# Graph attention: target rows stored as three bfloat16 parts, and fewer waits before each gather

### What is the reference?

```python
xl = (x @ W_l).reshape(n, H, C)
xr = (x @ W_r).reshape(n, H, C)
feat = xl[src] + xr[dst]
feat = jnp.where(feat >= 0, feat, NEG_SLOPE * feat)
logits = jnp.einsum('ehc,hc->eh', feat, att)
...
out = jax.ops.segment_sum(alpha[:, :, None] * xl[src], dst, num_segments=n)
```

### What does the change do?

The projection writes each `xr` row as three bfloat16 arrays: the row rounded to bfloat16 (ScalarE), the remainder rounded (VectorE), and the remainder of that (two subtractions on GpSimd). The row in memory grows from 268 x 4 to 804 x 2 bytes. In `attend` the node one-hot matrix is bfloat16, and the pick is three bfloat16 products that add up in PSUM in place of one float32 product; the identity and the sums stay float32. A gather waits, once the ring has gone round, for `sum_done` alone, and for the indices only at the first unit of a chunk. In `prepare_edges` three semaphores are folded into one.

```diff
@@ project_nodes
+        parts = sb("xr_parts", [P, RING, PARTS, XRW], BF16)
+        rest = sb("xr_rest", [P, 2, XRW])
...
-                    sp.wait_ge(xr_full, t + 1)
+                    sp.wait_ge(low_ready, t + 1)
...
-                    sp.dma_start(k.xr_rows[bass.ds(row, P), :], xr_sb[:, s, :]).then_inc(stored[s], 16)
+                    sp.dma_start(k.xr_rows[bass.ds(row, P), :], parts[:, s].rearrange("p a w -> p (a w)")).then_inc(stored[s], 16)
...
+                def rest_of(t, s):
+                    pool.wait_ge(high_ready, t + 1)
+                    wait_past(pool, low_ready, t - 1)
+                    nc.gpsimd.tensor_tensor(rest[:, s % 2, :], xr_sb[:, s, :], parts[:, s, 0, :], ALU.subtract).then_inc(rest_ready, 1)
+
+                def low_part(t, s):
+                    pool.wait_ge(mid_ready, t + 1)
+                    pool.wait_ge(rest_ready, t + 1)
+                    nc.gpsimd.tensor_tensor(parts[:, s, 2, :], rest[:, s % 2, :], parts[:, s, 1, :], ALU.subtract).then_inc(low_ready, 1)
+
+                def step(t, s):
+                    if not isinstance(t, int) or t < NTP:
+                        both_sides(t, s)
+                    if not isinstance(t, int) or 1 <= t <= NTP:
+                        rest_of(t - 1, (s - 1) % RING)
+                    if not isinstance(t, int) or t >= 2:
+                        low_part(t - 2, (s - 2) % RING)
...
+                def mid_part(t, s):
+                    dve.wait_ge(high_ready, t + 1)
+                    nc.vector.tensor_tensor(parts[:, s, 1, :], xr_sb[:, s, :], parts[:, s, 0, :], ALU.subtract).then_inc(mid_ready, 1)
...
+                def high_part(t, s):
+                    act.wait_ge(xr_full, t + 1)
+                    nc.scalar.copy(parts[:, s, 0, :], xr_sb[:, s, :]).then_inc(high_ready, 1)
@@ attend
-        xr_w = sb("a_xr_w", [P, XR, XRW])
+        xr_w = sb("a_xr_w", [P, XR, PARTS, XRW], BF16)
...
-        hot_n = sb("a_hot_n", [P, 2, QT, P])
+        hot_n = sb("a_hot_n", [P, 2, QT, P], BF16)
...
                 def gather(c, p, h):
-                    wait_past(pool, sum_done, c * NU + (h - RING + 1))
-                    wait_past(pool, f_done, c * NU + (h - LANDS + 1))
-                    pool.wait_ge(idx_ready, c + 1)
+
+                    if isinstance(c, int) and c * NU + h < RING:
+                        wait_past(pool, f_done, c * NU + (h - LANDS + 1))
+                    else:
+                        pool.wait_ge(sum_done, c * NU + (h - RING + 1))
+                    if h == 0:
+                        pool.wait_ge(idx_ready, c + 1)
...
-                        nc.tensor.matmul(f_ps[:, g, u, 0:XRW], hot_n[:, j % 2, 2 * g + u, :], xr_w[:, h % XR, :],
-                                         start=True, stop=False)
+                        for a in range(PARTS):
+                            nc.tensor.matmul(f_ps[:, g, u, 0:XRW], hot_n[:, j % 2, 2 * g + u, :], xr_w[:, h % XR, a, :],
+                                             start=(a == 0), stop=False)
@@ graph_ffn_kernel
-    k.xr_rows = dram("xr_rows", [COLS, XRW])
+    k.xr_rows = dram("xr_rows", [COLS, PARTS * XRW], BF16)
```

More of the change, by code:

```diff
@@ L51 @@
 XRW = XW + H
+PARTS = 3
 E = 8
@@ L180, in prepare_edges @@
         padded, loaded, iotas = sem("p_padded"), sem("p_loaded"), sem("p_iotas")
-        compared, counted, patterned = sem("p_compared"), sem("p_counted"), sem("p_patterned")
-        odd_ready, slots_ready = sem("p_odd_s"), sem("p_slots_s")
+        counted, patterned = sem("p_counted"), sem("p_patterned")
+        COMPARED, SLOTTED = 3, 4
         picked = [sem("p_picked0"), sem("p_picked1")]
@@ L262, in _ @@
                 nc.gpsimd.iota(ints[:, 3 * P:3 * P + 1], [[0, 1]], base=0, channel_multiplier=1).then_inc(iotas, 1)
-                pool.wait_ge(slots_ready, 1)
+                pool.wait_ge(patterned, SLOTTED)
                 pool.wait_ge(loaded, ALL_ROWS + 32)
@@ L290, in _ @@
                 link(nc.vector.tensor_copy(cols[:, :], turn_ps[:, 0:2 * P:P]))
-                nc.vector.tensor_copy(odd[:, :], turn_ps[:, P:2 * P]).then_inc(odd_ready, 1)
+                nc.vector.tensor_copy(odd[:, :], turn_ps[:, P:2 * P]).then_inc(patterned, 1)
                 link(nc.vector.tensor_scalar(unit[:, :], k.iota_row[:, 0:SG], float(P // 2), cols[:, 0:1], ALU.mult, ALU.add))
@@ L296, in _ @@
                 nc.vector.tensor_tensor(below[:, :, :], edge[:, None, :].to_broadcast([P, Q, NT - 1]),
-                                        last_f[:, :, None].to_broadcast([P, Q, NT - 1]), ALU.is_gt).then_inc(compared, 1)
+                                        last_f[:, :, None].to_broadcast([P, Q, NT - 1]), ALU.is_gt).then_inc(patterned, 1)
                 dve.wait_ge(counted, 1)
@@ L307, in _ @@
                 link(nc.vector.tensor_scalar(tile_f[:, :], tile_f[:, :], 2.0, cols[:, 1:2], ALU.mult, ALU.add))
-                nc.vector.tensor_scalar(tile_i[:, :], tile_f[:, :], float(ETP - 1), None, ALU.min).then_inc(slots_ready, 1)
+                nc.vector.tensor_scalar(tile_i[:, :], tile_f[:, :], float(ETP - 1), None, ALU.min).then_inc(patterned, 1)
                 link(nc.vector.tensor_scalar(blk_at[:, :], blk[:, :], float(P), None, ALU.mult))
@@ L400, in _ @@
                 last.then_inc(turned, 1)
-                pe.wait_ge(odd_ready, 1)
-                pe.wait_ge(compared, 1)
+                pe.wait_ge(patterned, COMPARED)
                 nc.tensor.matmul(count_ps[:, 0:Q * (NT - 1)], odd[:, :], below[:, :, :].rearrange("p q b -> p (q b)"),
@@ L480, in project_nodes @@
         mm_done, x_ready, f_ready, g_ready, xr_full = sem("n_mm"), sem("n_x"), sem("n_f"), sem("n_g"), sem("n_xr_full")
+        high_ready, mid_ready, rest_ready, low_ready = sem("n_high"), sem("n_mid"), sem("n_rest"), sem("n_low")
         stored = [sem(f"n_stored{s}") for s in range(RING)]
@@ L507, in both_sides @@
                     nc.gpsimd.tensor_tensor(f_sb[:, s % 2, :], xl_sb[:, s, :], xr_sb[:, s, 0:XW], ALU.add).then_inc(f_ready, 1)
-                tiles(pool, NTP, RING, RING, both_sides)
+                def rest_of(t, s):
[13 more added lines that the diff above has]
+                        low_part(t - 2, (s - 2) % RING)
+                tiles(pool, NTP, RING, RING, step)
+                for t in (NTP, NTP + 1):
+                    step(t, t % RING)
             @block.vector
@@ L528, in self_logits @@
                     nc.vector.tensor_reduce(xr_sb[:, s, XW:XRW], heads_of(g_sb[:, b, :]), AX.X, ALU.add).then_inc(xr_full, 1)
+                    if not isinstance(t, int) or t >= 1:
+                        mid_part(t - 1, (s - 1) % RING)
+                def mid_part(t, s):
+                    dve.wait_ge(high_ready, t + 1)
+                    nc.vector.tensor_tensor(parts[:, s, 1, :], xr_sb[:, s, :], parts[:, s, 0, :], ALU.subtract).then_inc(mid_ready, 1)
                 for t in range(AHEAD):
@@ L548, in _ @@
                     self_logits(t, t % RING)
+                mid_part(NTP - 1, (NTP - 1) % RING)
             @block.scalar
@@ L563, in take_x @@
                     nc.scalar.copy(xr_sb[:, s, 0:XW], xr_ps[:, s % 2, 0:XW]).then_inc(x_ready, 1)
+                    if not isinstance(t, int) or t >= 1:
+                        high_part(t - 1, (s - 1) % RING)
+                def high_part(t, s):
+                    act.wait_ge(xr_full, t + 1)
+                    nc.scalar.copy(parts[:, s, 0, :], xr_sb[:, s, :]).then_inc(high_ready, 1)
                 take_zt(0, 0)
@@ L574, in _ @@
                 take_x(NTP - 1, (NTP - 1) % RING)
+                high_part(NTP - 1, (NTP - 1) % RING)
                 for s in range(RING):
@@ L806, in loads @@
                             rows = k.xr_rows.rearrange("(b p) w -> b p w", p=P)[bass.ds(blocks[g], 1)]
-                            sp.dma_start(xr_w[:, h % XR, :], rows.rearrange("o p w -> (o p) w")).then_inc(xr_in[h % XR], 16)
+                            sp.dma_start(xr_w[:, h % XR].rearrange("p a w -> p (a w)"), rows.rearrange("o p w -> (o p) w")).then_inc(xr_in[h % XR], 16)
                 loads(0, 0)
```

### What did one profiled run look like?

One profiled execution on the slowest core, in us unless ns is written; L12 is line 12 of the kernel. 1 busy time (PEld: TensorE's weight loads), 2 busy tenths in 40 slices (PEclk: granted clock), 3 DMA queues, 4 the chain that ended last, 5 costly groups with the idle time before them and its releaser, 6 DMA issues. The chain is left out here.

```text
span 2438.2 us, 46976 instructions
## 1 busy us (share of the span) xinstructions
PE 2098.4 (86%) x9585; PEld 1765.4 (72%) x9586; DVE 1587.3 (65%) x3467; ACT 1237.1 (51%) x3093; POOL 1277.6 (52%) x1265
## 2 busy tenths in 40 slices
PE   2978999999999999999999997368576399999960
PEld 1766888888888888888888885257466288888850
DVE  5756898898898898888888888944644111111104
ACT  2434677677666676676666675244432132223210
POOL 3347776676767776676677671910067422222220
PEclk9989999999999999999999999579555599999985
DMA  7557666666666666666666561520423544444429
GB/s 210 183 195 188 177 167 169 168 166 169 167 165 169 169 166 168 165 170 168 163 170 168 162 174 48 174 86 3 120 70 87 156 132 137 139 139 143 138 73 288
DMA packets 275842, 369.94 MB, mean 152 GB/s; under 512 B 52575, under 2 KB 218875, under 8 KB 275795
## 3 DMA queue, kind: packets, MB, share of 16 engines
q1 hardware_dynamic: 190267, 197.08, 27.9%
q0 software_dynamic: 63232, 152.33, 24.1%
q10 hardware_dynamic: 22296, 20.01, 2.6%
HBM read 312.82 MB, written 58.22 MB: 152 GB/s over the span
## 5 line engine op out<-in xcount | busy, mean ns | idle before, releaser
L774 POOL DMA_INDIRECT ring<-xl_rows,a_idx x928 | 917.7, 989 | 385.2 <-issue 344.7
L1079 PE MATMUL a_f_ps<-a_xr_w,a_hot_n 128*128 128x268 f32 x1856 | 577.0, 393 | 21.1 <-DMA ring<-xl_rows,a_idx 20.9
L1081 PE MATMUL a_f_ps<-ring,ident 128*128 128x264 f32 x1856 | 566.4, 387 | 0.0
L1092 PE MATMUL a_o_ps<-ring,a_hot_e 128*128 128x264 f32 x1856 | 493.9, 390 | 3.1 <-DVE acc L977 1.5
L947 DVE SCALAR_TENSOR_TENSOR a_pos<-a_f_ps,att_ext 128x528 f32<-128x528 f32 x464 | 325.7, 702 | 152.1 <-PE a_f_ps L1081 151.6
L1079 PEld LDWEIGHTS a_f_ps<-a_xr_w,a_hot_n 128*128 128x128 f32 x1856 | 345.9, 191 | 84.0 <-DVE a_ones L939 13.0
L1081 PEld LDWEIGHTS a_f_ps<-ring,ident 128*128 128x128 f32 x1856 | 353.9, 191 | 67.3
L1092 PEld LDWEIGHTS a_o_ps<-ring,a_hot_e 128*128 128x128 f32 x1856 | 344.0, 190 | 66.0 <-issue 6.9
L957 DVE TENSOR_REDUCE a_lg<-a_pos 128x8 f32<-128x528 f32 x464 | 323.4, 697 | 0.8
L965 DVE TENSOR_TENSOR ring<-ring (+1 forms) x464 | 316.3, 682 | 0.0
L841 ACT ACTIVATE a_far_e<-iota_row,a_near_rel 128x128 f32<-128x128 f32 x928 | 296.0, 391 | 1.2
(11 more groups left out here) (309 smaller groups left out, 2201.2 us busy)
## 6 DMA issues: line engine op xcount, KB each, us to landing
a_xr_w<-xr_rows SPq DMA_DIRECT2D x464, 134.0 KB, 3.0
a_rel_bc<-rel_rows SPq DMA_DIRECT2D x232, 128.0 KB
x_w<-in_L_ffn_W_dram SPq DMA_DIRECT2D x56, 512.0 KB, 3.9
ring<-xl_rows,a_idx POOLq DMA_INDIRECT x928
ring<-disp_rows SPq DMA_DIRECT2D x56, 257.0 KB, 2.7
ring<-moe_rows SPq DMA_DIRECT2D x10, 1120.0 KB
xr_rows<-xr_sb SPq DMA_DIRECT2D x50, 134.0 KB, 1.9
xl_rows<-xl_sb SPq DMA_DIRECT2D x50, 132.0 KB, 1.8
```

Of the source, the lines that this page charges most:

```text
L774: nc.gpsimd.indirect_dma_start(xl_e[:, p * T + 2 * h + u, :], None, k.xl_rows, bass.IndirectOffsetOnAxis(ap=idx[:, p, 2 * h + u:2 * h + u ...
L1079: nc.tensor.matmul(f_ps[:, g, u, 0:XRW], hot_n[:, j % 2, 2 * g + u, :], xr_w[:, h % XR, :], start=True, stop=False)
L1081: last = nc.tensor.matmul(f_ps[:, g, u, 0:XW], k.ident[:, :], xl_e[:, p * T + 2 * h + u, :], start=False, stop=True)
L1092: last = nc.tensor.matmul(o_ps[:, hh % 2, 0:XW], hot_e[:, j % 2, 2 * g + u, :], xl_e[:, pp * T + 2 * hh + u, :], start=(u == 0), stop=(u = ...
```

### How fast was the old version?

| what | value |
|---|---|
| median of 3 runs | 2441.3 us (2440.11 to 2443.7) |
| profiled execution | 2440.04 us |
| its span in the trace | 2438.2 us |
| TensorE busy | 2098.4 us (86%) |
| VectorE busy | 1587.3 us (65%) |
| ScalarE busy | 1237.1 us (51%) |
| GpSimd busy | 1277.6 us (52%) |
| DMA, mean over the span | 152 GB/s |
| load of `a_xr_w` | 464 loads, 134.0 KB each, 3.0 us from issue to landing |
| first and last gather of `xl` rows | 168.7 and 1465.9 us |

### What was predicted before the run?

TensorE was taken to bound the attention, with GpSimd close behind, and GpSimd to pace the changed projection. From 2441 us, 65 saved in the attention and 21 added by the projection gave 2397 us, range 2345 to 2455 us.

### What happened to the run time?

Run time went down by 0.75%.

The kernel takes 2423.27 us (median of 8 runs, 2420.6 to 2424.33) against 2441.04 us for the kernel before beside it. The ratio is 0.9925, with a 95% interval of 0.9914 to 0.9936: 18 us faster, where 44 us were forecast. The profiled execution has a span of 2418.8 us.

A forecast was written before the change was run, and what follows sets the result against it.

The forecast's parts named there:

- Six bfloat16 records of 0.11 us for four float32 ones of 0.22 us: Attention on TensorE: a bfloat16 record takes one cycle a column, saving 0.22 us a unit, 103 us over 464 units.
- the strongest case for the other side: Attention: bfloat16 records cost as much as float32, adding 204 us; kernel 2666 us. Chance of slower by over 0.2%: 0.16.
- A unit of the attention at 2.66 us: Attention: GpSimd and engines waiting for each other limit a unit to 2.66 us, 0.14 us less, 65 us in all.
- Fewer waits shorten GpSimd's issue time: Attention gathers: issue time of 0.39 us before each gather shrinks somewhat, perhaps 0.05 us a unit.
- The loads of the target rows grow by half and cost nothing: Attention: larger row loads were given no cost, as DMA stands at 0.64 and loads run eight units ahead.
- GpSimd's three operations need 2.34 us a block of the projection and set the pace: Projection: GpSimd replaces TensorE's pace of about 2.0 us a block, adding 0.34 us times 50, 17 us.
- 4 us for the last block's parts: End of the projection: the last block's parts add about 4 us.

### Why was the prediction right in direction and wrong in size?

The measured time, 2423 us, lay within the range of 2345 to 2455 us, but the gain was 18 us where 44 were forecast. The main cause of the small gain is GpSimd's part of the three-way split in the projection. The attention gained 74 us and the projection took 50 of them back, 46 through GpSimd's two subtractions: with these left out and the sizes of all that is stored, loaded and multiplied kept, the kernel took 2371.8 us, and the projection 109.3 us in place of 155.2. The attention came out 9 us better than forecast and what stands before it 33 us worse (54 in place of 21), so by luck the first miss hid a part of the second in the total.

- **Six bfloat16 records of 0.11 us for four float32 ones of 0.22 us, 0.22 us less in a unit: right but for a little.** They follow each other at 0.117 us, weight loads hidden, so that a unit saves 0.19 us on TensorE, 89 us over 464 units in place of 103 (0.22 times 464 is 102). That settles the strongest case for the other side, a bfloat16 record as dear as a float32 one. The Trainium skill, page "TensorE: Matmul & The Clock Gate", section "Back-to-back issue gap", gives N/2.4 + 2.5 ns as the gap of a single matmul at full clock, 114 ns for 268 columns, an estimate from the page. For a stream of weight loads and matmuls, which this is, the same section gives lower figures, 81 ns at N = 128 and 131 ns at N = 512, on a straight line between them about 99 ns at 268, an estimate too. The trace, with 117 ns, agrees with the first and not with the second.
- **A unit of the attention at 2.66 us, limited by GpSimd and by engines that wait for each other, 65 us in all: nearly right.** It took 2.65 us, and the attention gained 74.3 us. With half of the gathers left out the unit fell to 2.61 us, TensorE's own pace, and the attention to 93 us less than before, about what the records save. With one of three products left out it stayed at 2.63 us, while GpSimd issued a gather every 1.32 us without rest. So two limits lie within 2% of each other: 2.61 us on TensorE and 2.63 us on GpSimd's gathers. Whether the second is GpSimd's issue or the transfers behind it wasn't separated.
- **Fewer waits shorten GpSimd's issue time, by 0.05 us a unit perhaps: no gain.** With the three waits put back in the changed kernel the attention took 1226.9 us against 1225.7, and the kernel 2416.6 us, no slower than the change; with the single wait alone in the kernel before the kernel took 2440.7 us against 2440.3. The 0.39 us before a gather that I read as a cost of issuing held time in which GpSimd had nothing to hurry for: where it is full, 0.30 us remain.
- **The loads of the target rows grow by half and cost nothing: right so far.** The DMA share rose from 0.62 to 0.73 in the attention, and the rows of the targets appear in none of the longest waits.
- **GpSimd's three operations need 2.34 us a block of the projection and set the pace, 17 us in all, and 4 us for the last block's parts: this is the step that failed.** The 4 us were right (4.2), and so was the pace of before (2.0 us a block outside the stop in the middle). But the pace of after was 3.1 us a block, and the 17 us came to 49.7. Two things were missing.

  First, the ring, to which the forecast gave nothing. A place of the four is free once its block is stored, and the store moved from the end of the sums to the end of a chain of four operations on three engines, two steps later. ScalarE waited 71.5 us for it. The loop can be costed from the trace of after: a block's third part is the last thing done in the second step after its own. In that step ScalarE's two copies (0.66 us) and GpSimd's three operations (0.74, 0.70, 0.88 us) follow each other, then two store issues of 0.33 us, then 2.3 us until the larger one lands: 5.9 us for the two steps that are left of four, about 3.0 us a step, an estimate, against 3.1 us measured. With eight places in the ring ScalarE's wait was gone but for 1.0 us and the projection took 128.4 us, 27 us less.

  Second, the remaining 23 us, against the 17 of the forecast. With eight places GpSimd worked without a gap in the second half of the projection, at 2.44 us a block where before it was 1.99: near the forecast 2.34, and 11 us in all. In the first half a block took 2.58 us in place of 2.02, 12 us in all, and there VectorE was busy 55.00 of 55 us: it has the statistics of the layer norm as well, its own subtraction for the second part, which the forecast didn't count, and a product with the attention vector that grew from 0.43 to 0.92 us beside GpSimd's subtractions. How much of the 23 us is due to that growth alone wasn't measured.

I had counted each engine's busy time for a block, and not the latency of the loop through which a buffer comes back.

### What carries over to other kernels?

When a stage gets a longer chain between "computed" and "stored", cost the loop and not only the engines: places in the ring times the pace must cover the time from filling a place to its store's landing, and steps of software pipelining count in full. Here four places at GpSimd's 2.44 us cover 9.8 us, while two steps of delay and the loop of 6.0 us make 10.9 us, an estimate; eight places cover 19.5 us. A gain in a large stage that is bound by one engine is cut off where the next engine's work fills the unit, so add up each engine's issue pace (start to start, not the busy mean) before putting a value on the saved records. And a wait before an instruction of an engine with slack is worth nothing, however much "issue" time stands before it: one wait in place of three, alone in the kernel before, moved it by 0.4 us of 2440.

### What did the runs show of the hardware?

VectorE and GpSimd slowed each other where both worked in on-chip memory. VectorE's product of `f_sb` with the attention vector took 0.433 us at the median before, 0.909 us with GpSimd's subtractions beside it, and 0.421 us with these left out. GpSimd's addition took 0.744 us at the median before and 0.931 us with eight places in the projection's ring, where VectorE was busy in 119.9 of the 125 us from 60 to 185 us. In the same kernel VectorE's normalising step, one tensor and two columns of constants, took 0.83 us at the median where it had taken 0.41; it took 0.76 us with the subtractions left out, beside GpSimd's addition alone. One of them with eight places:

```profile
144.42 0.83 DVE L546 TENSOR_SCALAR z_sb<-ring,ln_mean,ln_rstd 128x256 f32 x1
```

The Trainium skill, page "GPSIMD Engine Reference", section "Key points", says that GpSimd shares its ways into SBUF with VectorE and that they contend for instructions of VectorE in a mode that uses two ports or with two inputs from SBUF; the product has two inputs from SBUF, and the trace agrees for it: it needs twice its time. In one block with eight places VectorE's product starts 0.10 us into GpSimd's 0.74 us subtraction and ends 0.28 us after it, beside the next subtraction. Whether the normalising step, with one tensor for input, meets either of the page's conditions isn't shown by any run here.

The weight load of a bfloat16 record shows 98 ns against 190 ns for a float32 one, and neither showed in the pace of the records:

```profile
L1123 PEld LDWEIGHTS a_f_ps<-a_xr_w,a_hot_n 128*128 128x128 bf16 x2784 | 266.7, 98 | 194.7 <-issue 28.2
L1136 PEld LDWEIGHTS a_o_ps<-ring,a_hot_e 128*128 128x128 f32 x1856 | 343.5, 190 | 67.8 <-issue 7.7
```
